# Expert blocks that gather rows by token and accumulate weighted rows into memory, in place of dispatched and collected copies

**Profiler page.** One profiled execution on the slowest core, in us unless ns is written; L12 is line 12 of the kernel. 1 busy time (PEld: TensorE's weight loads), 2 busy tenths in 40 slices (PEclk: granted clock), 3 DMA queues, 4 the chain that ended last, 5 costly groups with the idle time before them and its releaser, 6 DMA issues. The chain is left out here.

```text
span 2511.5 us, 29852 instructions
## 1 busy us (share of the span) xinstructions
PE 1722.6 (69%) x8740; PEld 1452.7 (58%) x8740; DVE 1928.7 (77%) x3180; ACT 1029.1 (41%) x1581; POOL 840.2 (33%) x538
## 2 busy tenths in 40 slices
PE   0056663541999799999999999505566449884876
PEld 0045553531888677778777777404455348773765
DVE  9849997620667699988989889747999947775887
ACT  0046662220333344444444444204455444552554
POOL 0214442036000343433333434363343323330554
PEclk9987775565999899999999999857788779997998
DMA  4360000022000423333333332130000010001001
GB/s 119 134 219 1 0 0 3 0 88 90 1 0 0 138 94 107 112 121 121 121 121 118 117 121 88 59 94 15 0 0 0 1 38 1 0 0 35 9 25 34
DMA packets 84935, 147.34 MB, mean 59 GB/s; under 512 B 11664, under 2 KB 63376, under 8 KB 83728
## 3 DMA queue, kind: packets, MB, share of 16 engines
q1 hardware_dynamic: 78736, 129.91, 15.7%
q0 software_dynamic: 6144, 16.79, 2.1%
HBM read 105.77 MB, written 40.89 MB: 58 GB/s over the span
## 5 line engine op out<-in xcount | busy, mean ns | idle before, releaser
L1385 POOL TENSOR_TENSOR w_lo_r<-w_raw,w_hi_r 128x1024 fp32r<-128x1024 f32 x92 | 234.8, 2554 | 570.2 <-ACT w_hi_r L1441 570.2
L99 PE MATMUL p_r<-xs_hi,w_hi_r 128*128 (+1 forms) x736 | 301.8, 410 | 7.6 <-POOL w_lo_r L1385 4.1
L100 PE MATMUL p_r<-xs_lo,w_hi_r 128*128 (+1 forms) x736 | 295.9, 402 | 0.0
L101 PE MATMUL p_r<-xs_hi,w_lo_r 128*128 (+1 forms) x736 | 295.3, 401 | 0.0
L1191 DVE SCALAR_TENSOR_TENSOR gl_r<-li_r,g_r 128x512 f32<-128x512 f32 x92 | 242.8, 2639 | 3.2
L1154 ACT ACTIVATE lin_r<-p_r,b 128x512 f32<-128x512 f32 x184 | 125.1, 680 | 104.2 <-PE p_r L101 102.4
L99 PEld LDWEIGHTS p_r<-xs_hi,w_hi_r 128*128 128x128 f32 x736 | 143.4, 195 | 42.1 <-issue 8.2
L101 PEld LDWEIGHTS p_r<-xs_hi,w_lo_r 128*128 128x128 f32 x736 | 142.0, 193 | 33.6
L100 PEld LDWEIGHTS p_r<-xs_lo,w_hi_r 128*128 128x128 f32 x736 | 143.5, 195 | 29.6
L99 PE MATMUL p_s<-x_hi,w_hi_s 128*128 (+1 forms) x256 | 105.8, 413 | 66.9 <-PEq L1211 42.6
L1125 PE MATMUL p_y_r<-w_hi_r,hid_hi_r 128*128 128x256 f32 x368 | 110.4, 300 | 55.2 <-issue 53.2
(11 more groups left out here) (406 smaller groups left out, 5704.7 us busy)
## 6 DMA issues: line engine op xcount, KB each, us to landing
w_raw<-in_w SPq DMA_DIRECT2D x115, 512.0 KB, 4.3
slot_x<-zeros SPq DMA_DIRECT2D x1, 11776.0 KB, 36.5
x_in<-slot_x SPq DMA_DIRECT2D x23, 512.0 KB, 4.4
slot_y<-y_out SPq DMA_DIRECT2D x23, 512.0 KB, 3.2
h<-in_x SPq DMA_DIRECT2D x4, 1024.0 KB, 7.8
h_rows<-h SPq DMA_DIRECT2D x4, 1024.0 KB, 3.9
h<-h_rows SPq DMA_DIRECT2D x4, 1024.0 KB, 5.4
out_h<-h SPq DMA_DIRECT2D x8, 512.0 KB, 2.9
```

What stands on the lines that cost most here:

```text
L99: pe.matmul(out, w_hi, m_hi, start=(first and k == 0), stop=False)
L100: pe.matmul(out, w_hi, m_lo, start=False, stop=False)
L101: mm = pe.matmul(out, w_lo, m_hi, start=False, stop=(last and k == n - 1))
L1385: pool.tensor_tensor(u.w13_lo[:, j], w13_raw[:, j], u.w13_hi[:, j].bitcast(F32), ALU.subtract).then_inc(s.c13, 1)
```

**Timings so far.**

| what | us |
|---|---|
| median of 3 runs (2434.37 to 2438.51) | 2434.61 |
| span of the profiled execution | 2511.5 |
| TensorE, VectorE, ScalarE, GpSimd busy in it | 1722.6, 1928.7, 1029.1, 840.2 |
| w_lo_r (L1385), GpSimd, 92 of 128x1024 | 234.8 busy, 2554 ns each |
| gl_r (L1191), VectorE, 92 of 128x512 | 242.8 busy, 2639 ns each |
| in 834 to 1610 us (776 us, the routed experts): TensorE, VectorE, ScalarE, GpSimd busy; granted clock | 702.49, 677.00, 364.08, 291.22; 0.96 |
| in 535 to 619 us (84 us, the scatters): TensorE, VectorE busy | 36.37, 12.47 |
| in 1610 to 1710 us (ahead of the time mix): VectorE, GpSimd busy | 55.62, 65.90 |
| h<-h_rows, 1024 KB, issue to landing | 5.4 |
| slot_x<-zeros, 11776 KB, issue to landing | 36.5 |

**Reference program.**

```python
scores = jax.nn.softmax(xt @ gate_w.T, axis=-1)
_, idx = jax.lax.top_k(scores + gate_b, TOPK)
weights = jnp.take_along_axis(scores, idx, axis=-1)
comb = (weights[..., None] * jax.nn.one_hot(idx, E, dtype=xt.dtype)).sum(1)
def body(acc, p):
    ew1, eb1, ew3, eb3, ew2, eb2, ce = p
    h = swiglu((xt @ ew1 + eb1) * (xt @ ew3 + eb3))
    return (acc + ce[:, None] * (h @ ew2 + eb2), None)
routed, _ = jax.lax.scan(body, jnp.zeros_like(xt), (w1, b1, w3, b3, w2, b2, comb.T))
shared = swiglu((xt @ sw1 + sb1) * (xt @ sw3 + sb3)) @ sw2 + sb2
return (routed + shared).reshape(b, s, d)
```

**Patch.** A list of pairs (token, weight), one for each slot, takes the place of slot_x and slot_y. The gate stage stores the normalised rows by token (xn). During the shared expert the 64 scatters send 8-byte pairs to the list, and h with the shared result is stored to h_acc, block by block. In the routed stage GpSimd gathers the rows of block n + 1 by token, four indirect transfers, and after a block adds its weighted rows to h_acc, four indirect transfers that accumulate; ScalarE multiplies by the weights. Ahead of the time mix h is loaded back from h_acc. Cleared memory shrinks from slot_x to one block of xn and h_acc.

```diff
@@ gate_stage @@
+                with sp.Fori(0, NB, 1) as i:
+                    sp.wait_ge(s_xn, BT * (i + 1))
+                    sp.dma_start(xn_rows[ds(i * BLK, BLK), :].rearrange("(t p) d -> p t d", p=P), xn[:, ds(BT * i, BT)]).then_inc(s_keep, 16)
...
-                with pool.Fori(0, NB, 1) as i:
-                    pool.wait_ge(s_xn, BT * (i + 1))
-                    pool.tensor_copy(xn[:, ds(BT * i, BT)], xn_blk[:]).then_inc(s_keep, 1)
@@ shared_expert_stage @@
+                sp.wait_ge(s_sent, 16 * TOPK * NT)
+                sp.dma_start(route.token[:], scratch["slots"].rearrange("(n p) v -> p n v", p=P)).then_inc(s_tab, 16)
+                with sp.Fori(0, NB, 1) as i:
+                    sp.wait_ge(s.out, BT * (i + 1))
+                    sp.dma_start(scratch["h_acc"][ds(i * BLK, BLK), :].rearrange("(t p) d -> p t d", p=P), chip.h[:, ds(BT * i, BT)]).then_inc(s_h0, 16)
...
-                        pool.indirect_dma_start(slot_x, bass.IndirectOffsetOnAxis(ap=route.slot[:, c, t:t + 1], axis=0), xn[:, t], None).then_inc(s_sent, 16)
+                        pool.indirect_dma_start(scratch["slots"], bass.IndirectOffsetOnAxis(ap=route.slot[:, c, t:t + 1], axis=0), route.pair[:, c, t], None).then_inc(s_sent, 16)
@@ routed_experts_stage, GpSimd @@
+                def gather(n):
+                    if n >= 2:
+                        pool.wait_ge(s_tr, KT * (n - 1))
+                    for t in range(BT):
+                        pool.indirect_dma_start(x_in[:, n % 2, t], None, scratch["xn"],
+                                                bass.IndirectOffsetOnAxis(ap=route.token[:, BT * n + t, 0:1], axis=0)).then_inc(s_x[n % 2], 16)
+
+                def add_rows(n):
+                    pool.wait_ge(s_ys, BT * (n + 1))
+                    if n:
+                        pool.wait_ge(s_y, 16 * BT * n)
+                    for t in range(BT):
+                        pool.indirect_dma_start(scratch["h_acc"], bass.IndirectOffsetOnAxis(ap=route.token[:, BT * n + t, 0:1], axis=0),
+                                                y_out[:, n % 2, t], None, compute_op=ALU.add).then_inc(s_y, 16)
...
+                gather(0)
+                gather(1)
...
-                with pool.Fori(1, NRB - 1, 1) as n:
-
+                for n in range(1, NRB):
                     for j in range(NJ):
                         if j == LAG - 1:
                             split2(n)
-                        split13(n + 1, j)
-                split2(NRB - 1)
+                            if n + 1 < NRB:
+                                gather(n + 1)
+                        if n + 1 < NRB:
+                            split13(n + 1, j)
+                    add_rows(n - 1)
+                add_rows(NRB - 1)
+                pool.wait_ge(s_y, 16 * BT * NRB)
@@ routed_experts_stage, TensorE @@
-                def transposes(n, first=False):
-                    pe.wait_ge(s_x, 16 * (n + 1))
+                def transposes(n, parity, first=False):
+                    pe.wait_ge(s_x[parity], 8 * BT * (n - parity + 2))
...
                         if j == 1 and not last:
-                            transposes(n + 1)
...
+                            transposes(n + 1, 1 - parity)
@@ routed_experts_stage, ScalarE @@
+                def weighted(n):
+                    for t in range(BT):
+                        tile = y_out[:, ds(n % 2, 1), t]
+                        act.wait_ge(s.out, BT * n + t + 1)
+                        act.activation(tile, tile, ACT.Copy, scale=weight[:, ds(BT * n + t, 1), 1]).then_inc(s_ys, 1)
...
                         act_tile(act, u, s, n, j, bias, first, second)
+                        if j == LAG and not first:
+                            weighted(n - 1)
@@ time_mix_stage @@
+                for i in range(NB):
+                    sp.dma_start(chip.h[:, BT * i:BT * (i + 1)], h_acc[i * BLK:(i + 1) * BLK, :].rearrange("(t p) d -> p t d", p=P)).then_inc(s_got[i], 16)
...
-                        pool.indirect_dma_start(rows[:, t % RING, c], None, slot_y, bass.IndirectOffsetOnAxis(ap=route.slot[:, c, t:t + 1], axis=0)).then_inc(s_got[t % RING], 16)
...
-                        dve.scalar_tensor_tensor(out=chip.h[:, t], in0=rows[:, t % RING, c], scalar=route.weight[:, c, t:t + 1], in1=chip.h[:, t],
-                                                 op0=ALU.mult, op1=ALU.add).then_inc(s_add, 1)
-                    if t % BT == BT - 1:
-                        dve.wait_ge(s_add, TOPK * (t + 1))
-                        h_stats.block(dve, chip.h, chip.mv, t // BT)
+                for i in range(NB):
+                    dve.wait_ge(s_got[i], 16)
+                    h_stats.block(dve, chip.h, chip.mv, i)
```

More of the change, by code:

```diff
@@ L33 @@
 NRB = TOPK * NT // BT + E - 1
+NTOK = B * S
 SWIGLU_ALPHA, SWIGLU_LIMIT = 1.702, 7.0
@@ L341, in _, with attention_stage @@
                 settled()
-def attention_stage(chip, a, slot_x):
+def attention_stage(chip, a, scratch):
     nc = chip.nc
@@ L502, in _ @@
                 sp.wait_ge(s_zero, 1)
-                sp.dma_start(slot_x.rearrange("(n p) d -> p n d", p=P), zeros[:, :].unsqueeze(1).to_broadcast([P, NRB * BT, D])).then_inc(s_zeroed, 16)
-                sp.wait_ge(s_zeroed, 16)
+                sp.dma_start(scratch["xn"][NTOK:NTOK + BLK, :].rearrange("(n p) d -> p n d", p=P), zeros[:, :].unsqueeze(1).to_broadcast([P, BT, D])).then_inc(s_zeroed, 16)
+                sp.dma_start(scratch["h_acc"][NTOK:NTOK + BLK, :].rearrange("(n p) d -> p n d", p=P), zeros[:, :].unsqueeze(1).to_broadcast([P, BT, D])).then_inc(s_zeroed, 16)
+                sp.dma_start(scratch["slots"], a["slot_init"]).then_inc(s_zeroed, 16)
+                sp.wait_ge(s_zeroed, 48)
             @block.tensor
@@ L818, in sb, with gate_stage @@
             return ctx.enter_context(nc.sbuf_tensor(name, shape, dt))
-        self.weight = sb("choice_weight", [P, TOPK, NT])
+        self.pair = sb("choice_pair", [P, TOPK, NT, 2], U32)
+        self.token = sb("slot_token", [P, NRB * BT, 2], U32)
         self.slot = sb("choice_slot", [P, TOPK, NT], U32)
         self.expert = sb("block_expert", [1, NRB], I32)
-def gate_stage(chip, a, route, xn):
+def gate_stage(chip, a, route, xn, xn_rows):
     nc = chip.nc
@@ L837, in gate_stage @@
         rstd = sb("rstd_g", [P, NT])
-        xn_blk = sb("xn_g", [P, BT, D])
         x_full = sb("x_full_g", [P, 2, KT, BLK])
@@ L846, in gate_stage @@
         numbers = sb("numbers", [P, NRB])
+        token = sb("token", [P, NT], U32)
         later = sb("later", [P, E, NT])
@@ L887, in gate_stage @@
         s_cnt = sem("chosen_counted")
-        LOADS = 7
+        LOADS = 8
         with nc.Block() as block:
@@ L895, in _ @@
                                  (before[:], a["before"].rearrange("p (e f) -> p e f", e=E)),
-                                 (tri[:], a["tri"]), (ones[:], a["ones"]), (counts[:], a["counts"]), (numbers[:], a["numbers"])):
+                                 (tri[:], a["tri"]), (ones[:], a["ones"]), (counts[:], a["counts"]), (numbers[:], a["numbers"]),
+                                 (token[:, :], a["token_ids"])):
                     sp.dma_start(dst, src).then_inc(s_ld, 16)
+                with sp.Fori(0, NB, 1) as i:
+                    sp.wait_ge(s_xn, BT * (i + 1))
+                    sp.dma_start(xn_rows[ds(i * BLK, BLK), :].rearrange("(t p) d -> p t d", p=P), xn[:, ds(BT * i, BT)]).then_inc(s_keep, 16)
+                sp.wait_ge(s_keep, 16 * NB)
             @block.tensor
@@ L909, in transposes @@
                         for t in range(BT):
-                            mm = pe.transpose(p_t[kt][:, t * P:(t + 1) * P], xn_blk[:, t, kt * P:(kt + 1) * P], chip.ident[:, :])
+                            mm = pe.transpose(p_t[kt][:, t * P:(t + 1) * P], xn[:, BT * i + t, kt * P:(kt + 1) * P], chip.ident[:, :])
                         mm.then_inc(s_tr, 1)
@@ L924, in _ @@
                 gates(0, 0, first=True)
[L925 to L929, removed]
+                for i in range(2, NB):
+                    transposes(i)
+                    gates(i - 1, (i - 1) % 2)
                 gates(NB - 1, 1)
@@ L977, in rows @@
                         dve.wait_ge(s_tr, KT * i)
-                        dve.wait_ge(s_keep, i)
                     for t in range(BT):
-                        dve.tensor_scalar(xn_blk[:, t:t + 1], chip.h[:, ds(BT * i + t, 1)], chip.mv[:, ds(BT * i + t, 1), 0], rstd[:, ds(BT * i + t, 1)],
+                        dve.tensor_scalar(xn[:, ds(BT * i + t, 1)], chip.h[:, ds(BT * i + t, 1)], chip.mv[:, ds(BT * i + t, 1), 0], rstd[:, ds(BT * i + t, 1)],
                                           ALU.subtract, ALU.mult).then_inc(s_xn, 1)
@@ L1053, in _ @@
                     chain(dve.scalar_tensor_tensor(out=pick[:], in0=rank[:], scalar=float(c), in1=score[:], op0=ALU.is_equal, op1=ALU.mult))
-                    chain(dve.tensor_reduce(route.weight[:, c], pick[:], AX.X, ALU.add))
```

(83 more changed lines are left out.)

**Predicted.** It took TensorE as nearly always busy in the routed experts, VectorE close behind, with TensorE now stopping every block. Sum: 2434.6 + 210 + 10 - 67 - 25 - 5 = 2558 us, range 2475 to 2640.

**Outcome.** Slower: a run takes 8.1% more time than it did.

The changed kernel takes 2630.34 us (median, 2628.32 to 2638.05) against 2434.49: 1.081 times the time of before, 95% interval 1.079 to 1.082.

What follows compares the result with a forecast made beforehand.

Steps and rivals of the forecast that it cites:

- TensorE must stop at its transposes for rounding, split, four issues and landing: Routed experts, each block: about 1.1 + 2.5 us rounding and split, four issues at 1.29 us, some 2.5 landing: 11 us.
- a slow clock behind the stop: Routed experts, each block: the clock falls in a long stop, adding 1 to 3 us to the period.
- a period of 42 us instead of 32.0: Routed experts: a block takes about 42 us, 10 us more on 21 blocks, +210 us.
- The 7.05 us: Routed experts: time given to each of four tiles in the forecast period, beside 11 us of stop and 1 of transposes.
- about half of the 54.6 us wait of ScalarE during the scatters goes: The 64 scatters, cut from 1 KB to 8 bytes a row: half of ScalarE's wait may go, 25 us saved.
- 67 us back ahead of the time mix: Ahead of the time mix: 64 gathers and weighted sums removed, eight reloads and statistics take about 15 us; 67 us saved.
- 10 us lost at the last accumulation: End of the routed experts: the last weighted accumulation adds 10 us.
- 5 us from less clearing and one copy less in the gate stage: Zeroing and gate stage: less zeroing and a copy less save 5 us.
- The way to end faster that the prediction named: Routed experts: gathers land early, stop 3 us, whole scatter stall goes: 2384 us; chance of faster 0.08.

**Why the prediction held, and where its terms were off.**

The changed kernel took 196 us more, 2630.3 us where 2558 had been forecast: inside the range of 2475 to 2640, but near its upper end. The main cause of the 196 us is the place of the gather. In the changed kernel GpSimd gathers the next block's rows right behind the w2 split, TensorE transposes those rows right after its second tile, and the split can't begin before that tile's w2 products are done. So TensorE stands still in every block: 280.3 us in 22 waits. With the same gathers issued one block ahead and nothing else changed, the time fell from 2630.3 to 2427.3 us, under the 2434.0 of before. In the other direction, the kernel before with only its plain row load put behind the split, and no gather at all, took 2650.9 us (one execution).

- The prediction forecast that TensorE must stop at its transposes for rounding, split, four issues and landing: 11 us. Right: 12.9 us in the block that was read in the timeline, 263.5 us in 21 waits between 838 and 1740 us, which is 12.5 each. In that block the landing was 3.2 us where 2.5 had been put, and 0.9 us went by before ScalarE, still at work, began the rounding, which had no term.
- It forecast a slow clock behind the stop, 1 to 3 us a block. Right: transposes of 1.97 instead of 1.03 us, and about seven products 0.43 us apart instead of 0.23, together about 2.3 us in the block read (worked out from those rows), at a granted clock of 0.50; that of the stretch from 902 to 1500 us fell from 0.96 to 0.85.
- It forecast a period of 42 us instead of 32.0. Measured: 42.6 instead of 32.1. The 7.05 us that it gave to one of the four tiles of a block stood there without a source; in the kernel with the late plain load, one tile's w2 products follow the other's by 7.01 us (1204.30 to 1211.31), so it was close. It put 210 us on the term, 10 us each on 21 blocks. The first to the last result took 231.0 us more, 10.5 in each of 22 periods, and the stretch ahead of the first result another 8.0, which had no term at all: there the first gather is issued 13.0 us after ScalarE's last lin_s of the shared expert and the first transposes start 23.4 us after it, where the plain load and the transposes stood 9.6 and 13.4 us after it. Together this is 29 us more than the term.
- It forecast that about half of the 54.6 us wait of ScalarE during the scatters goes, 25 us. This is the step that failed. The wait belonged to the one profiled execution of before. Its span, 2511.5 us, lies 77 us over the median of the timed ones, 2434.6, and that should have been noticed: a wait that a trace shows is worth nothing if the trace's span holds time that the metric does not. With the scatters of before cut to 8 bytes a row, and nothing else changed, the time stayed at 2434.1 against 2434.0 us, and the trace of that kernel (2432.3 us, called the undisturbed trace below) has no such wait.
- It forecast 67 us back ahead of the time mix and 10 us lost at the last accumulation, 57 together. Measured: 45.2 (104.1 to 58.9). The loss was sized well: VectorE now waits 16.0 us between its last result and its next instruction, where it waited 4.1, 11.9 more, while the last four accumulating transfers are issued in 1.55 us each and land. The gain was 10 us too large: from that instruction to the first product of the time mix it is now 42.5 us, where it was 99.6, which gives 57.1. The prediction doesn't show how 67 comes about. It fits 82 less 15: in the disturbed trace of before, the weighted sums and statistics take 82 us (1626.6 to 1708.5). In the undisturbed trace they take 73.2 (1558.5 to 1631.7), and in the changed kernel the eight blocks of statistics take 17.2 (1807.5 to 1824.7).
- It forecast 5 us from less clearing and one copy less in the gate stage. The stretch up to the end of the shared expert is 1.1 us shorter: nearly nothing. That these transfers and the copy ran beside other work is likely, but wasn't tested.

The sum was 123 us and 196 were measured. Of the missing 73 us, 29 are blocks and their start, 25 the wait that didn't exist, 12 the stretch ahead of the time mix, 4 the clearing and the gate stage; the small rest is in the last stages and between profiled and timed executions. All of these misses went the same way, so none hid another.

The way to end faster that the prediction named, gathers that land early, is what the run with the gathers one block ahead did: its stop is gone altogether. It still isn't the gain that the removed stretch promises. Against the undisturbed trace, its stretch ahead of the time mix is 44.4 us shorter (59.7 against 104.1), but its blocks and their start are 37.8 us longer. GpSimd is busy for 408 of the 598 us from 902 to 1500, where it had 232. VectorE's instructions that meet GpSimd's splits are long:

```profile
1209.43 0.74 DVE L1181 SCALAR_TENSOR_TENSOR g_r<-p_r,b,lin_r 128x512 f32<-128x512 f32 x1
1210.21 3.86 DVE L1183 TENSOR_SCALAR g_r<-g_r 128x512 f32<-128x512 f32 x1
...
1210.80 2.98 POOL L1402 TENSOR_TENSOR w_lo_r<-w_raw,w_hi_r 128x1024 fp32r<-128x1024 f32 x1
...
1223.32 0.43 DVE L1183 TENSOR_SCALAR g_r<-g_r 128x512 f32<-128x512 f32 x1
1223.66 3.39 DVE L1171 TENSOR_TENSOR hid_lo_r<-hid_r,hid_hi_r 128x512 fp32r<-128x512 f32 x1
...
1224.08 2.42 POOL L1402 TENSOR_TENSOR w_lo_r<-w_raw,w_hi_r 128x1024 fp32r<-128x1024 f32 x1
```

The same clamp (L1183) takes 3.86 us where it meets the split of 1210.80 to 1213.78, and 0.43 where no split runs. It ends 0.3 us after that split, and the subtraction at 1223.66, which takes 0.68 elsewhere, ends 0.55 us after the split of 1224.08 to 1226.50. The Trainium skill has a reason: GpSimd and a VectorE instruction that needs the second port, by its mode or for two inputs in on-chip memory (the latter against a GpSimd instruction that reads this memory, as the split does), exclude each other from one port pair for a whole instruction (page "SBUF — State Buffer", section "SBUF: two separate sides"). The trace agrees in that VectorE's instruction ends just after the split's; which of the two goes first isn't clear from it, as VectorE's is profiled as starting 0.4 to 0.6 us before the split.

This meeting isn't new, however: in the undisturbed trace of the code as before the splits are as many, and there the product of gate and linear part (gl_r, L1191) takes 2.77 us in the median and 0.69 at the least. New is which instructions the splits meet, and what it costs: the five instructions of VectorE that are stretched in one kernel or the other (the two clamps, gl_r, hid_r and hid_lo_r) take 504.7 us from the first to the last result, where they took 464.6. That is 40.1 us more of VectorE's time, with 27.6 us more for the whole stretch, and TensorE has new waits for VectorE's li_r and g_r, 18.1 us. So the numbers point at this contention; that it, rather than the accumulations themselves or the four multiplications on ScalarE, holds the 27.6 us was not tested.

**What to carry to other kernels.**

Before a load moves to another engine's program, write down what stands ahead of it there, and who waits for it: a transfer that cost nothing because it was a block early costs its full length, and what precedes it, when it becomes the last link. Here, issuing the gather one block further ahead, at the same place of the program, was a change of a few lines and worth 203 us. And compare the span of a trace with the timed median before taking a wait out of it: a trace that is 77 us too long holds time that the timed executions don't have, and the wait may be part of it.

**What the runs showed of the hardware.**

- An indirect transfer of 128 rows costs GpSimd about the same time for rows of 8 bytes and of 1 KB: 961 and 969 ns, with 0.3 us between two. One of 1 KB rows that accumulates into memory takes 1578 ns. The split of 2.5 us is therefore as dear to GpSimd as two gathers with their gaps.
- A stop of TensorE of 12.9 us, and also one of 11.4, is followed by a stretch at the lower clock: a granted clock of 0.50 for 4.8 us behind the former and for 3.1 us behind the latter, each read in one block. The eight transposes behind both take 1.97 us instead of 1.03.
- A VectorE instruction of 128x512 values that meets GpSimd's split of 128x1024 takes up to 3.86 us instead of 0.43, or 2.77 instead of 0.69, and in the two rows shown ends 0.3 and 0.55 us after the split.
